# Writing out the first neighbour sum: SP's plain stores against POOL's scatter that leaves rows out

### Which function is being tuned?

```python
def spmm(edge_row, edge_col, edge_val, h):
    msgs = edge_val[:, None] * h[edge_col]
    return jax.ops.segment_sum(msgs, edge_row, num_segments=12500)
neigh = spmm(edge_row, edge_col, edge_val, h)
h = relu(concatenate([h, neigh], axis=1) @ W1 + b1)
neigh = spmm(edge_row, edge_col, edge_val, h)          # the second sum
```

### Which lines change?

In the first sum alone, three of the four groups of each batch (j = 0, 1, 2) no longer go out by SP's stores. POOL writes them with an indirect scatter whose row numbers lie in a table `sum_row` (row of the group plus the partition's number), with `bounds_check=NP - 1` and `oob_is_err=False`: rows of a number above 12543, those of the spare places, are left out. SP still stores the fourth group of each batch (232 stores), whole, to its place or to a spare one. About three quarters of the 98 groups that count are among the scattered 696; the other 620 or so scatters have only rows that are left out.

For this SP fetches the table once, spread to all partitions, ahead of its first load; DVE turns it into row numbers with two instructions ahead of its first `hot`; POOL waits for these, and then for each running sum. The running sum of group k now waits for whichever of the two wrote group k-8. POOL's stage ends when its scatters have landed. The counts that the second sum waits for are adapted.

```diff
+        by_rows = [k % SUM_BATCH != SUM_BATCH - 1 for k in range(STEPS)]
+        sum_row = arena[:, 0:STEPS].bitcast(I32)
+        sum_row_f = arena[:, table:table + STEPS]
+
+        def stored_by(k):
+            stores = sum_scattered if by_rows[k] else sum_stored
+            return stores[k % SPARE], 16 * (k // SPARE + 1)
+
+        def whole_stores(r):
+            return sum(not by_rows[k] for k in range(r, STEPS, SPARE))
...
# sp_sum, stores(i)
                     k = SUM_BATCH * i + j
+                    if layer == 0 and by_rows[k]:
+                        continue
                     yield i + 0.9 + 0.25 * j
...
# sp_sum, ahead of the loads
             if layer == 0:
                 for s in early_semaphores:
                     sp.sem_clear(s)
+                sp.dma_start(sum_row, group_store_dram[0:STEPS].partition_broadcast(P)).then_inc(sum_rows_landed, 16)
...
# dve_sum, adds(i)
-                    before_ = layer * STEPS // SPARE + k // SPARE
-                    if before_:
-                        dve.wait_ge(sum_stored[k % SPARE], 16 * before_)
+                    if k >= SPARE:
+                        if layer:
+                            dve.wait_ge(sum_stored[k % SPARE], 16 * (whole_stores(k % SPARE) + k // SPARE))
+                        else:
+                            dve.wait_ge(*stored_by(k - SPARE))
...
# dve_sum, ahead of hot and adds
+            if layer == 0:
+                dve.wait_ge(sum_rows_landed, 16)
+                dve.tensor_copy(sum_row_f, sum_row).then_inc(sum_rows_made, 1)
+                dve.wait_ge(sum_rows_made, 1)
+                dve.tensor_scalar(sum_row, sum_row_f, row_index[:, 0:1], None, ALU.add).then_inc(sum_rows_made, 1)
...
# pool_sum, layer 0
+            pool.wait_ge(sum_rows_made, 2)
+            for k in range(STEPS):
+                if by_rows[k]:
+                    pool.wait_ge(summed, k + 2)
+                    pool.indirect_dma_start(neighbours_dram[0], bass.IndirectOffsetOnAxis(ap=sum_row[:, k:k + 1], axis=0),
+                                            sums[:, k % SPARE, 0:ROW], None, bounds_check=NP - 1, oob_is_err=False
+                                            ).then_inc(sum_scattered[k % SPARE], 16)
+            end_stage(pool, *((sum_scattered[r], 16 * STEPS // SPARE) for r in range(SPARE) if not whole_stores(r)))
```

More of the change, by code:

```diff
@@ L1106, in gnn_mamba_kernel @@
         sum_stored = semaphores("sum_stored", SPARE)
+        sum_scattered = semaphores("sum_scattered", SPARE)
+        sum_rows_landed = semaphore("sum_rows_landed")
+        sum_rows_made = semaphore("sum_rows_made")
         kept = semaphore("kept")
@@ L1132, in sp_sum @@
                     sp.sem_clear(s)
+                sp.dma_start(sum_row, group_store_dram[0:STEPS].partition_broadcast(P)).then_inc(sum_rows_landed, 16)
             before_ = [sp_pieces(sp, q) for q in range(RANK_PIECES)] if layer else [loads(i) for i in range(SUM_BATCHES)]
             weave(*before_, *(stores(i) for i in range(SUM_BATCHES)))
-            end_stage(sp, *((sum_stored[r], 16 * STEPS // SPARE * (layer + 1)) for r in range(SPARE)))
+            end_stage(sp, *((sum_stored[r], 16 * (whole_stores(r) + layer * STEPS // SPARE)) for r in range(SPARE)
+                            if layer or whole_stores(r)))
         def pe_sum(pe, layer):
@@ L1204, in pool_sum @@
                                             ).then_inc(near_landed[s % NEARS // NEAR_PART], 16)
-            end_stage(pool)
+                end_stage(pool)
+                return
+            pool.wait_ge(sum_rows_made, 2)
[6 more added lines that the diff above has]
+            end_stage(pool, *((sum_scattered[r], 16 * STEPS // SPARE) for r in range(SPARE) if not whole_stores(r)))
         x1_turned = [work[:, i * D:(i + 1) * D] for i in range(2)]
```

### Where does the old version spend its time?

The page is one execution under the profiler, slowest core; times in us unless marked ns, Lnnn a source line. Parts: engine busy times, 40 slices in busy tenths (PEclk is TensorE's granted clock), DMA queues, the critical chain, the costliest instruction groups (busy, mean ns, idle before and its releaser), DMA issues.

```text
span 12302.6 us, 149642 instructions
## 1 busy us (share of the span) xinstructions
PE 8288.4 (67%) x29482; PEld 5460.6 (44%) x29648; DVE 8745.9 (71%) x17143; ACT 4999.9 (41%) x14979; POOL 7227.3 (59%) x6790
## 2 busy tenths in 40 slices
PE   2567777777677776666666655777777777776666
PEld 2434444444455554443444433444444444444554
DVE  4555555555455544998899646898888988887887
ACT  0133333333100013333333324766766766674444
POOL 0067777777200015777777744777777777774444
PEclk6889999999899998666656668898988888888888
DMA  4466666666899986555555586666666656661111
GB/s 154 167 212 222 222 222 222 222 222 220 250 287 287 285 258 187 153 149 155 156 154 149 153 150 185 163 164 167 171 165 163 165 163 165 169 179 57 44 45 39
DMA packets 1571890, 2171.76 MB, mean 177 GB/s; under 512 B 345547, under 2 KB 1101344, under 8 KB 1570204
## 3 DMA queue, kind: packets, MB, share of 16 engines
q1 hardware_dynamic: 1293660, 1395.65, 37.4%
q0 software_dynamic: 277312, 766.53, 22.9%
HBM read 1253.03 MB, written 910.83 MB: 176 GB/s over the span
## 4 chain that ended last, share of the span: by engine, by line
PE 25%; DMA 17%; POOL 16%; issue 15%; DVE 15%; ACT 7%; SPq 3%; DVEq 0%; POOLq 0%; ACTq 0%
POOL slots_dram L1085 6%; PE bank L1151 6%; DMA ring_mem<-slots_dram 6%; POOL ring_mem L1202 5%; DMA slots_dram<-ring_mem,work 4%; POOL ring_mem L1868 3%; PE bank L574 3%; PE bank L2133 3%; DVE arena L1822 3%; DMA neighbours_dram<-sums 3%; PE bank L1542 2%; DVE sums L1191 2%; PE bank L1593 2%; PE bank L985 2%; PE bank L2142 1%
## 5 line engine op out<-in xcount | busy, mean ns | idle before, releaser
L1151 PE MATMUL bank<-ring_mem,select_mem 128*128 128x257 f32 (+1 forms) x7424 | 2487.6, 495 | 1354.9 <-DVE sums L1191 683.3
L1151 PEld LDWEIGHTS bank<-ring_mem,select_mem 128*128 128x128 f32 x7424 | 1737.5, 246 | 2104.8 <-DVE sums L1191 1021.9
L1085 POOL DMA_INDIRECT slots_dram<-ring_mem,work x1856 | 1931.7, 1041 | 1025.1 <-issue 514.9
L1868 POOL DMA_INDIRECT ring_mem<-proj_dram,source_row x1856 | 2079.8, 1121 | 569.9 <-issue 422.0
L1202 POOL DMA_INDIRECT ring_mem<-product_dram,arena x1856 | 1878.3, 1012 | 620.3 <-issue 537.2
L1167 ACT ACTIVATE ring_mem<-ring_mem,arena 128x256 f32<-128x256 f32 x1856 | 791.2, 496 | 1720.4 <-DMA ring_mem<-product_dram,arena 1720.4
L1635 ACT ACTIVATE ring_mem<-ring_mem 128x64 f32<-128x64 f32 x5568 | 1442.7, 335 | 0.0
L909 DVE TENSOR_SCALAR_CACHE_REDUCE arena<-arena,work 128x2048 bf16<-128x2048 f32 (+9 forms) x777 | 1438.1, 1851 | 2.0 <-DMA arena<-keys_dram 1.9
L1191 DVE SCALAR_TENSOR_TENSOR sums<-sums,arena,bank 128x257 f32<-128x257 f32 (+1 forms) x1856 | 891.4, 480 | 517.7 <-issue 300.1
L985 PE MATMUL bank<-work,ident 128*128 128x490 f32 x928 | 540.7, 666 | 838.8 <-DVE work L1035 838.8
L1822 DVE TENSOR_TENSOR_SCAN arena<-arena 128x512 f32<-128x512 f32 (+1 forms) x800 | 1094.5, 1384 | 0.6 <-issue 0.4
(11 more groups left out here) (451 smaller groups left out, 15896.5 us busy)
## 6 DMA issues: line engine op xcount, KB each, us to landing
ring_mem<-slots_dram SPq DMA_DIRECT2D x232, 1040.0 KB, 8.1
neighbours_dram<-sums SPq DMA_DIRECT2D x1856, 130.0 KB, 4.7
agg_dram<-sums SPq DMA_DIRECT2D x928, 130.5 KB, 3.6
ring_mem<-product_dram SPq DMA_DIRECT2D x928, 128.0 KB, 3.2
select_mem<-target_hot_dram SPq DMA_DIRECT2D x155, 512.0 KB, 5.6
local_mem<-local_dram SPq DMA_DIRECT2D x464, 128.0 KB, 4.5
target_hot_dram<-select_mem SPq DMA_DIRECT2D x232, 256.0 KB, 3.1
target_hot_dram<-W SPq DMA_DIRECT2D x232, 256.0 KB, 3.2
```

Of the source, the lines that this page charges most:

```text
L1085: pool.indirect_dma_start(slots_dram, bass.IndirectOffsetOnAxis(ap=slot_row[i % MR][:, x:x + 1], axis=0), rows_[:, x, :], None).then_inc(p ...
L1151: mm = pe.matmul(GROUP_BANK[k % 4][:, 0:D if layer else D + 1], source_hot[i % 2][:, x, :], rows_, start=(g == 0), stop=(g == G - 1))
L1868: pool.indirect_dma_start(ring3[:, r, x, :], None, proj_dram, bass.IndirectOffsetOnAxis(ap=source_row[:, g, k:k + 1], axis=0)).then_inc(at ...
```

### What were the times without the change?

| | |
|---|---|
| time, median of 3 runs | 12305.45 us (12274.37 to 12307.04) |
| the profiled execution | 12304.39 us, its span 12302.6 us |
| busy of the span | PE 67%, DVE 71%, POOL 59%, ACT 41% |
| moved by DMA | 2171.76 MB, 177 GB/s over the span |

### What did the forecast say?

DMA engines, full with loads and stores, were taken to bound the first sum. Afterwards POOL's 4.35 us times 232 batches, 1009 us, with both ends 1025 against 1309.5, gave 12020 us; own range 11940 to 12140, overall 11905 to 12315.

### What happened to the run time?

The kernel now needs 1.5% less time.

The changed kernel takes 12112.55 us (median of 4 runs, 12097.9 to 12132.89), the kernel before 12306.25 us on the same chips; the ratio is 0.985, 95% interval 0.9825 to 0.987. That is 194 us less, where the forecast had 284 us less, 12020 us. The profiled execution has a span of 12116.4 us, 186 less than before.

What follows compares the result with a forecast made beforehand.

Steps and rivals of the forecast that it cites:

- What bounds the kernel before: First neighbour sum: DMA engines full at share 0.97 and 286 GB/s, loads sharing them with stores, 5.60 us per batch.
- Bytes: First sum's DMA after the change: 1.240 MB per batch, at most 4.34 us, left-out rows taken to move nothing.
- POOL's price: First sum: three scatters at 1.27 us plus 0.54 us beside DVE's matrices, 4.35 us per batch.
- a dear test of bounds: Upper case for POOL's scatters in the first sum: 1.43 us each, 4.83 us per batch, total 12132 us.
- The rival of cheaper left-out rows: First sum: POOL finishes scatters that write nothing sooner, PE sets 3.9 us per batch; total 11916 us, chance 0.17.
- The sum: First sum's pace is the largest of DMA, POOL and PE, 4.35 us per batch; stage 1025 us, gain 284 us.
- The wait for a free buffer of sums: DVE's sum of group k waits for group k-8's write; only hands on POOL's pace, so nothing extra.
- PE's floor: PE's sixteen matmuls in the first sum take at least 3.73 us per batch, unchanged by the change.
- Start and end: Filling and draining of the first sum grow from 10.5 to 16 us through the row table and last scatters.
- Nothing saved: First sum: left-out rows still pass through the DMA engines, pace stays 5.60 us; total 12310 us, chance 0.10.
- POOL becomes a slower bound: First sum: the bounds test lengthens scatters beyond 1.69 us, 6.0 us per batch; total 12403 us, chance 0.11.
- POOL in DVE's way: First sum: one scatter per batch waits out DVE's whole matrix instruction, 5.04 us per batch; total 12180 us, chance 0.06.

Runs made afterwards that it cites:

- e6: The changed kernel without the test of bounds, so POOL's scatters also write the rows of the spare places; 12326.93 us, ratio 1.002.
- e8: The kernel before with four buffers for loads in place of three; 12243.4 us, ratio 0.992.
- e4: The changed kernel with four load buffers and, in the first sum, DVE's selection matrices reading column numbers from PSUM; 11961.8 us, ratio 0.973.
- e10: The changed kernel with its three buffers, only the column numbers for DVE's matrices read from PSUM; ratio 0.982.
- e2: The changed kernel with four buffers for loads in place of three; 12043.37 us, ratio 0.979.
- e5: The changed kernel with DVE's next matrices behind the fourth sum and SP's store of that sum ahead of the load; 12046.84 us, ratio 0.979.
- e11: The kernel before with four load buffers, SP storing only the 98 groups that count, written in for these inputs, without POOL; 11837.83 us, ratio 0.961.
- e9: The changed kernel with four load buffers and all four groups of a batch scattered by POOL; 12342.41 us, ratio 1.000.

### Why was the prediction right or wrong?

**What bounds the kernel before** was right in that bytes matter: e6, which keeps the bytes and only moves the stores, is no faster, and the changed kernel, which differs from e6 only by the rows it leaves out, is. It was wrong that the DMA engines are full at a share of 0.97 and 286 GB/s: e8 got 305.

**Bytes** were right: 1.240 MB forecast, 1.247 measured. The unknown price of a left-out row on the DMA engines was taken as nothing, between 0 and 0.35 us per scatter. The mean scatter takes 0.063 us, of which the scatters that do write make 0.04 (8.70 MB in 569 is 0.115 of a full one, at 0.355 us); about 0.02 us is left for the packets that write nothing.

**POOL's price** was right: 4.35 us forecast, 4.24 measured, made up of 0.984 us, 0.30 between, and 0.13 for the lock where the forecast had 0.97, 0.30 and 0.18. The forecast's upper bound, a dear test of bounds, was far off: 13 ns. The rival of cheaper left-out rows fell too: the median is 0.984 us, though nine in ten scatters write nothing, and e4's 0.982 to 0.995 us take in both kinds.

**The sum** is the step that failed: "the pace is 4.35 us", as the largest of DMA's 4.34, POOL's 4.35 and PE's 3.73. The pace was 4.74 to 4.75, and 0.4 us times 232 batches is the 90 us that are missing. The largest of three costs side by side is the pace only if no engine has to wait for the others in a circle. Here the load of batch i+4 waits for a buffer that PE frees only after a sum that stands on DVE behind the matrices of batch i+2, which wait for a load. That ring is 9.6 us for two batches, and e10, with POOL 0.39 us cheaper per batch, still runs at 4.72. With a fourth buffer the forecast's sum comes out: e2 runs at 4.43 us with POOL 97% full, and at 12043 us it is 23 us from the forecast.

That 12112.55 us lies in the forecast's own range of 11940 to 12140 is luck: the upper end came from 4.83 us per batch for a dear test of bounds, and the measured 4.74 from a ring that the forecast didn't have.

The ring could have been read before: the first wait of the kernel before was DVE for loads, loads took 8.1 us to land, and there were three buffers. "Its loads don't come earlier for it, since they wait for PE" was costed at nothing; it was the price. In the kernel before, the 8.1 us of landing stood for full engines and for the ring at once, and the rows don't part the two. Read as in the changed kernel, its timeline gives the same ring:

```profile
3804.43 0.40 SPq L1120 DMA_DIRECT2D ring_mem<-slots_dram  x1
...
3812.57 1.23 DVE L1178 TENSOR_TENSOR select_mem<-column,ring_mem 128x1024 f32<-128x1024 f32 x1 [2.30 <-DMA ring_mem<-slots_dram]
```

From the load that landed at 3801.59 to the one that goes out at 3804.43 and lands at 3812.57 it is 10.98 us for two batches, where the example after had 9.60; the landing, 8.14 against 6.76 us, makes all of that difference. In these two examples the change bought a shorter landing in the same ring. SP's order is part of the ring before: of its 197 loads 129 waited for PE, 91 us in all, and the others came behind SP's own stores.

**The wait for a free buffer of sums** was right as far as it went: 16 us of 900. The sign that the forecast named, DVE waiting for scatters and no longer for loads, did not come in the changed kernel; it came in e2 (225 of 900 us), e4 and e5, once the ring was open.

**PE's floor** of 3.73 us was 0.2 too high: e11 runs at 3.53, with the matmuls of one batch running on into those of the next. It changed nothing.

**Start and end**: 16 us forecast; 1118.1 - 232 x 4.74 = 18 us. **SP's** lost stores were rightly costed at nothing by themselves, as e6 shows.

**The rivals.** "Nothing saved" is what e6 shows, without the test of bounds; with it, it is excluded. "POOL becomes a slower bound" needs 1.69 us per scatter; it has 1.41. "POOL in DVE's way", 12180 us, needs 5.04 / 3 = 1.68; the same 1.41 excludes it. None of them was the ring.

### What carries over to other kernels?

Where the costs per engine lie close together, as 3.73 to 4.35 us do here, follow one buffer round: from the issue of its load over its landing and every instruction that stands in front of its reader in program order, to the wait that frees it. That ring over the buffers in it is a floor of its own, which no engine's busy share shows. Here a write that nobody reads was worth leaving out even at 1.4 us of POOL each, as long as POOL stayed below the pace; with all four scattered (e9) it no longer was.

### What did the runs show of the hardware?

A scatter of 128 rows by POOL costs it 0.971 us without a test of bounds (e6), 0.984 us with it, and 0.30 us to the next, whether its rows are written or left out (e4); on the DMA engines it is 48 packets either way, and 0.355 us written against 0.063 us in the mean where nine of ten write nothing. DVE's operation with two tensor inputs in SBUF lengthened these scatters to 1.126 us in the mean (e2), and with one of the two in PSUM they were 0.984 us (e4). A DMA share of 0.97 at 286 GB/s left room for 305 GB/s at 1.03 with the same transfers and one more buffer (e8).
